# A small transformer on eight cores: the front part written out in small steps per engine with named banks, and 12 products of zeros instead of 9

## The chip, the cores and the metric

The program runs on all 8 NeuronCores of one Trainium2 chip (trn2), in two dies of four cores. Each core computes its own 128 tokens and nothing is exchanged between cores. The metric is the device time of the slowest core in microseconds (us), lower is better.

## The reference, cut to what matters

```python
x = layernorm(x + attention0(x))      # relu(q.k/4 + 0.1), causal, rows divided by their sum; 16 heads of 16
x = layernorm(x + ffn0(x))            # input and hidden go through a Hadamard transform with random signs
x = layernorm(x + attention1(x))      # 32 query heads, 8 key heads of 64, rms norm, rope, window of 64, softmax
x = layernorm(x + ffn1(x))            # silu(gate) * up, hidden 1024
```

`x` is 2 x 512 x 256, all float32. A core needs 64 tokens ahead of its own 128 (`NA` = 192 tokens, the halo and its own) because of the window of the second attention, and all 512 positions up to its last token as keys of the first one (`TT` = 4 tiles of 128 keys).

## The kernel before, in words

Five engine programs run side by side and are tied by semaphores. TensorE (PE) writes into eight PSUM banks. A step calls `claim`, which takes a bank and waits until every earlier reader of it has emptied it; the readers (`take`) are VectorE (DVE) and ScalarE (ACT). Banks 6 and 7 hold sums over many steps; the others come from a ring 0 to 5 in turn. One list, `STEPS`, sets the order of all engines: each engine walks through it and does its own part of every step (`do[step]`), so the order of PE, ACT, DVE and GpSimd (POOL) is the same by construction.

The part of the program that matters here, called the front below, goes up to the Hadamard products:

- `warm`: 9 products of zeros into bank 6 while the first inputs are loaded, so that PE has been active before the real work.
- `qk0`: queries (192 columns) and keys (512 columns) of the first attention, in two halves m of 8 heads and two halves kb of the contraction; all four outputs for kb = 0 (input `first_0`), then all four for kb = 1 (`first_1`). DVE and ACT copy them out; the queries are multiplied by `parity`, a part of the input `early`.
- `scores0(m, kb)`: products of a key tile with the queries, one bank for each of four groups g of heads. DVE and ACT each apply the relu to two of the four (L839, L706). For kb = 3 a mask is first written into the banks with a product (L381). For kb = 2 the halo's columns are masked by POOL afterwards (L1023, semaphore `masked`).
- `v0`: the values. `pv0(m, kb)`: weights times values, summed over kb in bank 6 + m (L404). The order of kb in `scores0` is 2, 3, 0, 1.
- POOL's `tree_piece` (L1012): 12 additions and subtractions of 128 x 512 on the weights of the down projection (input `down0`), a Hadamard transform in three levels n of four pieces. In the order before POOL first does the mask of m = 0, then 5 pieces, then the mask of m = 1, then 7 pieces. PE's `prep_down(0)` (L472) waits for all 12 (`tree_done`).
- `turn0`, `at0`, `wo0`: the sums of a half m are turned, divided by the row sums on DVE, turned back, copied by ACT and multiplied by the output weights (L417, L424, L436), onto residual rows that ACT has written with `seed` (L682).
- `ln_stats` and `ln_rows`: the layernorm: DVE statistics, the power of -1/2 on POOL (L1028), rows on DVE (L864). Four more products of zeros stand behind it on PE. `xt`: transposes (L446), copied out with signs (L725, L873). `hada`: two outputs of two products each (L463, L464), copied out (L747, L880), input of the first `ffn` (L486).
- `prep_down(c)`, `sign_down(c)`, `scale_down(c)`: four parts of the down weights on PE, ACT (L741) and POOL (L1037).

Behind the front come the first ffn, the second attention (with its own per-engine tables of steps and named banks) and the last ffn. The SyncE (SP) queue issues all loads in one order: `first` in two halves, `early`, `w_vo`, `down0`, `later`, `x_rows` and the later weights.

## Time and profile before

| | us |
|---|---|
| median of 2 runs | 127.2 (127.13 to 127.28) |
| profiled execution, its own time | 127.26 |
| its span, slowest core (core 4) | 125.5 |
| shortest span of a core (core 7) | 122.7 |
| PE busy on core 4 | 109.0 (87%) |
| DVE, ACT, POOL busy on core 4 | 59.2, 53.8, 41.8 |

The span goes from the first to the last instruction of a core; 127.26 - 125.5 = 1.76 us lie around it. "Busy" of PE counts matmuls that are pipelined. The chain of waits is the work that ended last, followed back step by step. In it "issue" is time in which an engine waited for nothing that the profile shows. A float32 product is recorded as two matmuls, so a row with x2 is one product of the code.

### The profile page before, as it was taken

How to read it: one execution, taken by the hardware profiler on the slowest of the kernel's cores; microseconds unless marked ns; L12 is line 12 of the kernel's file. 1: busy time of each engine (PE TensorE's matmuls, PEld its weight loads, DVE VectorE, ACT ScalarE, POOL GpSimd, SP SyncE). 2: the span in 40 equal slices, each digit the busy share in tenths (PEclk: the TensorE clock that was granted, in tenths of full speed). 3: DMA queues.
4: the chain of work that ended last, by engine and by line, in shares of the span. 5: the costliest groups of instructions: out<-in, count | busy, mean ns of one | idle time of the engine just before them, and what ended most of it. 6: DMA issues, size and time to landing. Idle time of an engine off the chain costs nothing.

```text
span 125.5 us, 2652 instructions; the slowest of 8 cores (122.7 to 125.5 us)
## 1 busy us (share of the span) xinstructions
PE 109.0 (87%) x992; PEld 79.4 (63%) x992; DVE 59.2 (47%) x200; ACT 53.8 (43%) x156; POOL 41.8 (33%) x49
## 2 busy tenths in 40 slices
PE   6499996898978699999999997978999989689960
PEld 2165562445444389997799876656777767299930
DVE  6003525546123612444429878888789620421231
ACT  4001544645127573124224333877787966122100
POOL 0000099399910924000122395855243000100000
PEclk9967999999999999999999999999999999999996
DMA  2899999999989971000000000000000000000001
GB/s 29 210 267 311 321 306 347 342 343 321 353 326 337 340 298 47 8 3 0 0 0 0 0 5 0 0 5 0 8 3 0 5 0 0 0 0 8 0 0 42
DMA packets 2461, 14.38 MB, mean 115 GB/s; under 512 B 272, under 2 KB 528, under 8 KB 1296
## 3 DMA queue, kind: packets, MB, share of 16 engines
q1 hardware_dynamic: 2448, 14.21, 34.9%
q8 instruction: 8, 0.13, 0.4%
q14 instruction: 5, 0.04, 0.1%
HBM read 14.08 MB, written 0.13 MB: 113 GB/s over the span
## 4 chain that ended last, share of the span: by engine, by line
PE 66%; issue 14%; DVE 8%; DMA 5%; ACT 3%; POOL 1%; POOLq 0%; DVEq 0%; ACTq 0%
PE psum L486 8%; PE psum L519 6%; PE psum L387 5%; PE psum L618 5%; DMA x_t_and_w_qk<-in_first 5%; PE psum L580 4%; PE psum L356 4%; PE psum L472 3%; PE psum L369 3%; PE psum L544 3%; PE psum L404 3%; PE psum L505 3%; DVE scores_bounded L964 3%; PE psum L497 2%; PE psum L603 2%
## 5 line engine op out<-in xcount | busy, mean ns | idle before, releaser
L1028 POOL TENSOR_TENSOR ln_rstd<-ln_var_eps,minus_half 128x1 f32<-128x1 f32 x6 | 3.3, 551 | 46.2 <-DVE ln_var_eps L859 46.2
L1012 POOL TENSOR_TENSOR down_tree<-down_tree 128x512 f32<-128x512 f32 x12 | 14.9, 1269 | 0.2
L780 ACT ACTIVATE probs<-scores_bounded,minus_max 128x128 f32<-128x128 f32 x32 | 12.4, 390 | 2.4 <-DVE minus_max L964 2.4
L1059 POOL TENSOR_TENSOR rms_inverse_q<-sums_q,minus_half 128x4 f32<-128x4 f32 x8 | 8.7, 1089 | 8.8 <-DVE sums_q L955 8.8
L486 PE MATMUL psum<-x_t_hadamard,ug 128*128 128x192 f32 x64 | 11.4, 326 | 0.0
L486 PEld LDWEIGHTS psum<-x_t_hadamard,ug 128*128 128x128 f32 x64 | 10.7, 190 | 0.7 <-issue 0.4
L706 ACT ACTIVATE weights_t<-psum,minus_threshold 128x384 f32<-128x384 f32 (+1 forms) x16 | 8.0, 550 | 7.5 <-PE psum L387 7.5
L839 DVE TENSOR_SCALAR weights_t<-psum 128x384 f32<-128x384 f32 (+1 forms) x16 | 7.6, 519 | 7.1 <-PE psum L387 7.0
L964 DVE CUSTOM_DVE_ANT_0 scores_bounded<-psum,tables,rms_inverse_q 128x128 f32<-128x128 f32 x32 | 9.3, 347 | 3.3 <-PE psum L580 3.3
L618 PE MATMUL psum<-w_out,out_t 128*128 128x256 f32 x32 | 8.2, 389 | 0.6 <-ACT out_t L795 0.5
L486 PEld LDWEIGHTS psum<-x_t_layer,ug 128*128 128x128 f32 x64 | 8.0, 192 | 0.9 <-ACT x_t_layer L727 0.6
L486 PE MATMUL psum<-x_t_layer,ug 128*128 128x128 f32 x64 | 8.2, 276 | 0.4 <-ACT x_t_layer L727 0.4
L387 PE MATMUL psum<-q_t_by_parity,k_t 32*128 32x384 f32 (+1 forms) x64 | 7.0, 504 | 1.7 <-DVE weights_t L839 1.7
L519 PE MATMUL psum<-x_t_layer,w_q 128*128 128x128 f32 x64 | 8.5, 281 | 0.0
L1023 POOL TENSOR_TENSOR weights_t<-weights_t,early_constants 128x512 f32<-128x512 f32 x2 | 2.5, 1267 | 16.7 <-ACT weights_t L706 14.6
L519 PEld LDWEIGHTS psum<-x_t_layer,w_q 128*128 128x128 f32 x64 | 7.7, 191 | 0.4 <-issue 0.2
L857 DVE BATCH_NORM_STATS2 ln_stats<-psum 128x6 f32<-128x256 f32 x6 | 2.6, 430 | 10.6 <-PE psum L618 5.2
L889 DVE SCALAR_TENSOR_TENSOR hidden<-psum,later_constants,silu_gate 128x192 f32<-128x192 f32 x8 | 3.3, 417 | 8.8 <-ACT silu_gate L757 8.8
L580 PE MATMUL psum<-k_t,roped_q 32*64 32x128 f32 x256 | 5.6, 280 | 1.9 <-DVE minus_max L964 1.7
L757 ACT ACTIVATE silu_gate<-psum,later_constants 128x192 f32<-128x192 f32 x8 | 3.4, 421 | 8.7 <-PE psum L486 8.7
L339 PE MATMUL psum<-zeros 128*128 128x512 bf16 x18 | 5.8, 472 | 1.0 <-DVE zeros L984 1.0
L618 PEld LDWEIGHTS psum<-w_out,out_t 128*128 128x128 f32 x32 | 5.6, 190 | 1.6 <-ACT out_t L795 1.0
(119 smaller groups left out, 209.2 us busy)
## 6 DMA issues: line engine op xcount, KB each, us to landing
ug<-in_ug SPq DMA_DIRECT2D x2, 1024.0 KB, 16.0
w_q<-in_w_q SPq DMA_DIRECT2D x2, 1024.0 KB, 24.5
w_out<-in_wout SPq DMA_DIRECT2D x1, 2048.0 KB, 31.5
ug<-in_ug SPq DMA_DIRECT2D x1, 2048.0 KB, 12.6
x_t_and_w_qk<-in_first SPq DMA_DIRECT2D x2, 512.0 KB, 6.6
down_tree<-in_down SPq DMA_DIRECT2D x1, 1024.0 KB, 12.7
w_kv<-in_w_kv SPq DMA_DIRECT2D x1, 1024.0 KB, 20.0
down<-in_down SPq DMA_DIRECT2D x1, 1024.0 KB, 32.1
```

Of the source, the lines that this page charges most:

```text
L339: mm = nc.tensor.matmul(o, zeros[:], zeros[:].rearrange("p (a n) -> p a n", a=1).to_broadcast([P, 4, P]), start=True, stop=True)
L387: nc.tensor.matmul(o[:, 0:2 * n], k0t[r, m, kb * P:(kb + 1) * P], q0t[r, m, :, NA - n:NA], start=kb < TT - 1, stop=True, skip_group_check= ...
L486: mm = nc.tensor.matmul(o[:, (1 - u) * wide:(2 - u) * wide], ug[:, kb, n, u, :], x[:, kb, a0:NA], start=kb == 0, stop=kb == KB - 1)
L519: mm = nc.tensor.matmul(o[:, z * OWN:(z + 1) * OWN], w_q1[:, u, kb, z, :], x2[:, kb, HALO:NA], start=kb == 0, stop=kb == KB - 1)
L580: mm = nc.tensor.matmul(o[qb * WIN:(qb + 1) * WIN, 0:P], qt[g, u, z, qb * WIN:(qb + 1) * WIN], kt[g, u // 4, z, qb * WIN:qb * WIN + P], st ...
L618: mm = nc.tensor.matmul(o[:, 0:C], a1[:, v % 2, b * n + g, :], wout[:, 2 * u + b, :], start=False, stop=u == NU - 1 and b == 1, skip_group ...
L706: nc.scalar.activation(wt[:, m, kb, g, :, NA - n:NA], o[:, 0:2 * n].rearrange("p (a q) -> p a q", a=2), ACT.Relu, bias=bias0[:]).then_inc( ...
L780: e = nc.scalar.activation(pr[:, u % 3, r, :], sm[:, u % 3, r, :], ACT.Exp, bias=negm[:, u, r:r + 1], scale=-1.0, accum_out=psum1[:, u, r: ...
L839: nc.vector.tensor_scalar(wt[:, m, kb, g, :, NA - n:NA], o[:, 0:2 * n].rearrange("p (a q) -> p a q", a=2), -ATTN_THRESHOLD, 0.0, ALU.add, ...
L964: nc.vector.tensor_tensor_reduce(sm[:, u % 3, r, :], o[:, 0:P], near, rq[:, u, r:r + 1], 3e38, ALU.add, ALU.min, negm[:, u, r:r + 1]).then ...
L1012: nc.gpsimd.tensor_tensor(o[:, :, z, :, cols], a[:, :, 0, :, cols], a[:, :, 1, :, cols], ALU.subtract if z else ALU.add).then_inc(tree_don ...
L1059: nc.gpsimd.tensor_tensor(rq[:, u, :], ss_q[:, u, :], half[:, 0:4], ALU.pow).then_inc(rq_done, 1)
```

## The change

The front becomes one step, `("front",)`. Each engine has a table of its own (`FRONT_TENSOR`, `FRONT_SCALAR`, `FRONT_VECTOR`, `FRONT_GPSIMD`) and walks through that. The bank of each output is named in `FRONT_BANKS`; the ring for what follows runs 2, 3, 1, 0, 5, 4. `scores0`, `v0`, `pv0` waits are written per step: `pv0` waits for its half of the values and for all four groups of weights. The first products of zeros are 12, the four behind the layernorm are gone.

```diff
+FRONT_BANKS = {
+    "q0": (4, 4),
+    "k0": (5, 3),
...
+RING = (2, 3, 1, 0, 5, 4)
+PV_ORDER = (0, 1, 2, 3)
+FRONT_TENSOR = (
+    ("k0", 0, 0), ("q0", 0, 0), ("k0", 0, 1), ("q0", 0, 1), ("k0", 1, 0), ("scores0", 0, 0), ("q0", 1, 0),
...
-WARM = (9, 5, 4)
+WARM = (12, 5)
...
-    s = [("warm", WARM[0], 6), ("qk0",), ("scores0", 0, 2), ("v0", 0), ("scores0", 0, 3), ("v0", 1), ("scores0", 0, 0),
...
+    s = [("warm", WARM[0], 6), ("front",), ("seed", 1, 1), ("seed", 1, 0)]
...
+            def qk0(which, m, kb):
+
+                load_wait(pe, f"first_{kb}")
+                if kb == 0:
+                    acc[which, m] = claim((which, m), FRONT_BANKS[which][m])
...
-                banks = [claim(("scores0", m, kb, g)) for g in range(4)]
+                banks = [claim(("scores0", m, kb, g), FRONT_BANKS["scores0"][m][kb][g]) for g in range(4)]
...
-                emptied(pe, ("scores0", m, kb, 2), ("scores0", m, kb, 3))
+                emptied(pe, ("v0", kb // 2), *[("scores0", m, kb, g) for g in range(4)])
...
-                    for _ in range(5 if args[0] == 0 else len(pieces)):
-                        tree_piece(*pieces.pop(0))
+            def front():
+                for step, *i in FRONT_GPSIMD:
+                    in_front[step](*i)
```

POOL's order. In the program before, the mask of m = 0 (L1023, `weights_t<-weights_t,early_constants`) stands ahead of all tree pieces (L1012):

```order
L1023 TENSOR_TENSOR weights_t<-weights_t,early_constants 128x8x64
L1012 TENSOR_TENSOR down_tree<-down_tree 128x4x128 x4
L1012 TENSOR_TENSOR down_tree<-down_tree 128x2x2x128
L1023 TENSOR_TENSOR weights_t<-weights_t,early_constants 128x8x64
L1012 TENSOR_TENSOR down_tree<-down_tree 128x2x2x128 x3
L1012 TENSOR_TENSOR down_tree<-down_tree 128x4x128 x4
L1028 TENSOR_TENSOR ln_rstd<-ln_var_eps,minus_half 128x1 x2
L1037 TENSOR_TENSOR down_folded<-down_folded,later_constants 128x512 x4
```

In the changed program, where the tree is L1067, the mask L1075, the power L1080 and the scaling L1089:

```order
L1067 TENSOR_TENSOR down_tree<-down_tree 128x4x128 x4
L1067 TENSOR_TENSOR down_tree<-down_tree 128x2x2x128 x2
L1075 TENSOR_TENSOR weights_t<-weights_t,early_constants 128x8x64
L1067 TENSOR_TENSOR down_tree<-down_tree 128x2x2x128 x2
L1067 TENSOR_TENSOR down_tree<-down_tree 128x4x128 x2
L1075 TENSOR_TENSOR weights_t<-weights_t,early_constants 128x8x64
L1067 TENSOR_TENSOR down_tree<-down_tree 128x4x128 x2
L1089 TENSOR_TENSOR down_folded<-down_folded,later_constants 128x512
L1080 TENSOR_TENSOR ln_rstd<-ln_var_eps,minus_half 128x1 x2
L1089 TENSOR_TENSOR down_folded<-down_folded,later_constants 128x512 x3
```

Six pieces now stand ahead of the first mask and ten ahead of the second; two are left behind it, and one scaling stands ahead of the two powers.

PE's order at the start, before (L351 queries, L356 keys, L387 scores, L369 values):

```order
L339 MATMUL psum<-zeros 128x512 x9
L351 MATMUL psum<-x_t_and_w_qk 128x192
L356 MATMUL psum<-x_t_and_w_qk 128x512
L351 MATMUL psum<-x_t_and_w_qk 128x192
L356 MATMUL psum<-x_t_and_w_qk 128x512
L351 MATMUL psum<-x_t_and_w_qk 128x192
L356 MATMUL psum<-x_t_and_w_qk 128x512
L351 MATMUL psum<-x_t_and_w_qk 128x192
L356 MATMUL psum<-x_t_and_w_qk 128x512
L387 MATMUL psum<-q_t_by_parity,k_t 128x384 x4
L369 MATMUL psum<-w_vo,x_t_and_w_qk 128x256 x4
```

and in the changed program (L389 queries and keys, L417 scores, L400 values):

```order
L375 MATMUL psum<-zeros 128x512 x12
L389 MATMUL psum<-x_t_and_w_qk 128x512
L389 MATMUL psum<-x_t_and_w_qk 128x192
L389 MATMUL psum<-x_t_and_w_qk 128x512
L389 MATMUL psum<-x_t_and_w_qk 128x192
L389 MATMUL psum<-x_t_and_w_qk 128x512
L417 MATMUL psum<-q_t_by_parity,k_t 128x384 x4
L389 MATMUL psum<-x_t_and_w_qk 128x192 x2
L389 MATMUL psum<-x_t_and_w_qk 128x512
L417 MATMUL psum<-q_t_by_parity,k_t 128x384 x4
L400 MATMUL psum<-w_vo,x_t_and_w_qk 128x256 x4
```

The half m = 0 is finished first, and the first scores stand ahead of three of the four products of m = 1.

PE's order behind the last sums of weights times values, before (L472 down weights, L417 and L424/L425 the two turnings, L436 output weights, L446 transposes of the rows):

```order
L404 MATMUL psum<-weights_t,v_and_ones 32x128 x8
L472 MATMUL psum<-down_tree,later_constants 128x512
L417 MATMUL psum<-early_constants,out_sums_t 128x128 x4
L436 MATMUL psum<-w_vo,out_t 128x256
L472 MATMUL psum<-down_tree,later_constants 128x512
L424 MATMUL psum<-early_constants,out_rows 128x64
L425 MATMUL psum<-early_constants,out_rows 128x128
L436 MATMUL psum<-w_vo,out_t 128x256 x2
L339 MATMUL psum<-zeros 128x512 x4
L446 MATMUL psum<-early_constants,x_rows 128x128 x2
L446 MATMUL psum<-early_constants,x_rows 128x64 x2
L472 MATMUL psum<-down_tree,later_constants 128x512
```

and in the changed program (L432 sums, L446 and L453/L454 the turnings, L512 down weights, L470 output weights, L480 transposes of the rows):

```order
L432 MATMUL psum<-weights_t,v_and_ones 32x128 x8
L446 MATMUL psum<-early_constants,out_sums_t 128x128 x8
L512 MATMUL psum<-down_tree,later_constants 128x512
L453 MATMUL psum<-early_constants,out_rows 128x64
L454 MATMUL psum<-early_constants,out_rows 128x128
L453 MATMUL psum<-early_constants,out_rows 128x64
L454 MATMUL psum<-early_constants,out_rows 128x128
L470 MATMUL psum<-w_vo,out_t 128x256 x4
L512 MATMUL psum<-down_tree,later_constants 128x512 x2
L480 MATMUL psum<-early_constants,x_rows 128x64 x2
L480 MATMUL psum<-early_constants,x_rows 128x128 x2
L512 MATMUL psum<-down_tree,later_constants 128x512
```

Both halves' turnings and all four output products now stand behind the last sums, with the first part of the down weights behind the turnings; the last part stands ahead of the Hadamard products and not behind them.

## Rows read from the trace of the kernel before

**Rows 1.** Spans and mean granted TensorE clock of two cores.
```profile
core 0: 123.6 us, clock 0.991
core 4: 125.5 us, clock 0.978
```

**Rows 2.** Chain of waits of core 4, front: start us, us, what.
```profile
13.21 0.86 PE psum L387 x8
...
20.48 0.35 issue
...
23.81 0.79 PE psum L404 x16
...
30.31 0.60 PE psum L417 x4
...
33.86 0.57 PE psum L404 x16
34.43 0.74 issue
35.17 1.10 PE psum L472 x2
...
36.70 0.43 PE psum L436 x2
...
37.99 0.20 PE psum L424
...
38.87 0.71 PE psum L436 x2
...
39.60 0.44 DVE ln_stats L857
...
40.52 0.55 POOL ln_rstd L1028
...
41.85 0.56 DVE x_rows L864
...
42.45 0.34 PE psum L446 x2
...
43.84 0.33 PE psum L463 x2
...
45.14 0.86 PE psum L472 x2
46.00 3.90 PE psum L486 x24
```

**Rows 3.** Busy time by stretch, core 4: PE, PEld, DVE, ACT, POOL, PEclk, DMA share, GB/s.
```profile
6.50:9.00 2.50, 2.48 (x7) 1.64 (x8) 0.00 (x0) 0.00 (x0) 0.00 (x0) 0.65 0.91 244
```

**Rows 4.** Timeline of PE, core 0: start us, us, instruction.
```profile
11.41 0.93 PE L387 MATMUL psum<-q_t_by_parity,k_t 32*128 32x384 f32 x8
```

**Rows 5.** The first input on core 4: its two issues, and from issue to landing.
```profile
L642 SPq DMA_DIRECT2D x_t_and_w_qk<-in_first x2: 376/406/435, 0.7 to 1.2; - x2
DMA to landing us min/median/max: 5.7/6.6/7.4
```

**Rows 6.** Timeline of DVE, core 4: in brackets the idle time and what ended it.
```profile
9.92 0.23 DVE L990 COPY v_and_ones<-early_constants 128x64 f32<-128x64 f32 x1 [6.84 <-DMA early_constants<-in_early]
```

**Rows 7.** Timeline of POOL, core 4, second mask and the last seven pieces.
```profile
25.07 1.27 POOL L1023 TENSOR_TENSOR weights_t<-weights_t,early_constants 128x512 f32<-128x512 f32 x1 [2.09 <-DVE weights_t L839]
26.30 8.76 POOL L1012 TENSOR_TENSOR down_tree<-down_tree 128x512 f32<-128x512 f32 x7
```

**Rows 8.** The tree's input on core 4: its issue, and from issue to landing.
```profile
L642 SPq DMA_DIRECT2D down_tree<-in_down x1: 935/935/935, 2.9 to 2.9; - x1
DMA to landing us min/median/max: 12.7/12.7/12.7
```

**Rows 9.** Timeline of POOL, core 0, the first five pieces.
```profile
15.37 6.29 POOL L1012 TENSOR_TENSOR down_tree<-down_tree 128x512 f32<-128x512 f32 x5 [0.38 <-DMA down_tree<-in_down]
```

**Rows 10.** Costliest groups of the page: busy, mean ns, idle before and its releaser.
```profile
L387 PE MATMUL psum<-q_t_by_parity,k_t 32*128 32x384 f32 (+1 forms) x64 | 7.0, 504 | 1.7 <-DVE weights_t L839 1.7
```

More of the change, by code:

```diff
@@ new lines, in relu, with out_sums @@
+            def relu(m, kb, g):
+                act.wait_ge(bias_set, 1)
+                n = NA if kb < TT - 1 else OWN
+                o, done = take(act, ("scores0", m, kb, g))
+                nc.scalar.activation(wt[:, m, kb, g, :, NA - n:NA], o[:, 0:2 * n].rearrange("p (a q) -> p a q", a=2),
+                                     ACT.Relu, bias=bias0[:]).then_inc(done, 1)
+            def out_sums(m):
+                o, done = take(act, ("pv0", m))
+                nc.scalar.copy(osb[:, m, :, :], o[:, 0:2 * NA].rearrange("p (i q) -> p i q", i=2)).then_inc(done, 1)
@@ L980, in attn1, with front @@
                     in_pass[step](i)
[L982 to L983 removed]
+            in_front = dict(constants=constants, k0=k0, q0=q0, v0=v0, relu=relu, turn0=turn0, ln_stats=ln_stats, ln_rows=ln_rows,
+                            xt_first=lambda w: xt(1, w), hada=hada)
+            def front():
+                for step, *i in FRONT_VECTOR:
+                    in_front[step](*i)
+            do = dict(front=front, ln_stats=ln_stats, ln_rows=ln_rows, xt=xt, ffn=ffn, rope_tables=rope_tables, attn1=attn1)
             nc.vector.memset(zeros[:], 0.0).then_inc(zeros_set, 1)
@@ L1069, in _, with front @@
             pool.wait_ge(half_set, 1)
-            pieces = [(n, piece) for n in range(3) for piece in range(4)]
-            do = dict(scores0=scores0, ln_stats=ln_stats, scale_down=scale_down, attn1=attn1)
+            in_front = dict(tree_piece=tree_piece, mask_halo=mask_halo, ln_stats=ln_stats, scale_down=scale_down)
+            def front():
+                for step, *i in FRONT_GPSIMD:
+                    in_front[step](*i)
+            do = dict(front=front, ln_stats=ln_stats, attn1=attn1)
             for step, *args in STEPS:
```

233 lines of the change are left out of this document (120 added, 113 removed), and 7 rows, old and new, of tables (FRONT_TENSOR, s).

## The prediction

> **What bounds the kernel now.** I read the spans of the cores first, because the slowest one is the metric. Core 4 takes 125.5 us, core 0 only 123.6 us [rows 1]. The two run the same program, so something early must differ. The chain of waits of core 4 [rows 2] shows where the front spends its time: nearly every row is PE, the first scores start at 13.2, the last product of weights times values ends at 34.43, and the first ffn starts at 46.00. The reader should see three things there.
>
> First, the start. On core 0 the first scores run at 11.41 [rows 4], on core 4 1.8 us later, though both wait for the same input. The busy time by stretch names the reason: between 6.5 and 9.0 core 4 had a granted clock of 0.65, a mix of the two levels 1.2 and 2.4 GHz [rows 3]. Ahead of it PE had had no work, between the nine products of zeros and the first input.
>
> Second, at 34.43 PE waits 0.74 us and then does a part of the down weights (1.10 us), though the turning behind it is on the path. The POOL timeline explains it: the seven tree pieces end at 26.30 + 8.76 = 35.06, and that part needs all twelve [rows 7]. Between its fifth piece and the second mask POOL was idle for 2.09 us.
>
> Third, from 34.43 to 46.00 there is a serial tail of 11.57 us: turning, output product, layernorm, transposes, Hadamard.
>
> **The change part by part, on core 4.** I place the first ffn anew, since everything behind it runs as before: its steps and banks are the same but for the ring's order. From 46.00 to the end of the span are 79.5 us.
>
> *The start.* Three more products of zeros shorten the idle time before the first input, which lands at 0.7 + 5.7 = 6.4 [rows 5]. Their cost is nothing where the input lands later than they end. On a core whose input lands earlier they can hold PE for a few tenths, on cores that are not the slowest. The gain is between 0 (the clock falls anyway) and 1.8 us (core 4 becomes as core 0). Then two waits are new. Keys and queries of m = 0 for both kb now come first, and the second half of the input lands at 1.2 + 7.4 = 8.6, while PE would be there at 6.5 + 0.86 + 0.33 = 7.7: 0.9 us. The queries need `early`, which DVE sees at 9.92 [rows 6]; behind its three constants (0.5) and the multiplication (0.6) the first scores start at 11.0, while PE has run dry at 10.6: 0.4 us. Queued behind that wait is all of PE, with three products of m = 1 that could have run.
>
> *The middle, by PE.* With core 0's start (11.41) and core 4's stretch from the first scores to the last product, 34.43 - 13.21 = 21.2, PE would end the middle at 32.6. Moved out of it behind the end are a turning (0.60), its turning back (0.5) and an output product (0.6): -1.7. New are the waits of 1.3. That gives 32.2 if no old stall goes. PE's waits for relus before scores were 1.7 us [rows 10]; named banks and other work in between can take away all of that: 30.5. So PE alone allows 30.5 to 32.2.
>
> *The middle, by POOL.* The second mask now stands behind ten pieces. The tree's input lands at 2.9 + 12.7 = 15.6 [rows 8]; that POOL starts at once there is seen on core 0, whose first piece waited for just that and began at 15.37 [rows 9]. A piece takes 8.76 / 7 = 1.25 us, a mask 1.27. Ten pieces and two masks end at 15.6 + 15.05 = 30.65. The first mask ends at 24.4 and may hold PE for up to 1 us, which costs nothing beside the later wait. Behind the second mask PE has two products of sums left, 0.79 and 0.57 [rows 2]: the middle ends at 32.05. This is inside what PE allows, 30.5 to 32.2. I take POOL's 32.05, because it is a chain of full engine time behind a landing that no new order moves. Against 34.43 this is -2.4 us. It also means that a slow clock at the start costs little on top, since PE would wait for POOL.
>
> *The tree.* Its end is two pieces later, 33.15. The first part of the down weights now stands behind two turnings, at 32.05 + 1.2 = 33.25: the wait of 0.74 and the part ahead of the turning are gone.
>
> *The tail.* From the end of the middle, by [rows 2]: two turnings 1.20; a part of the down weights 0.86 (under it and the turnings lie DVE's divisions); the first turning back 0.47; from the second to the output product behind ACT's copy 38.87 - 37.99 = 0.88; three output products 0.43 + 0.43 + 0.73; statistics until the power 40.52 - 39.60 = 0.92; power 0.55 and hand-over 0.05; rows 0.60; transposes 0.34; the last part of the down weights 0.86; four Hadamard products at 0.33, 1.32; the copy of the last one, which before lay under a part of the down weights, 0.4. Sum 10.04 us, where it was 11.57: -1.5 us. The two middle parts of the down weights fill PE while the layernorm runs, where four products of zeros stood; they cost nothing as long as they end before the rows do (1.72 against 2.1). The scaling ahead of the powers on POOL delays only the first power.
>
> *Sum.* First ffn at 32.05 + 10.05 = 42.1, that is 3.9 us earlier. Span 42.1 + 79.5 = 121.6. With 127.26 - 125.5 = 1.76 around it: 123.4 us. The profiled execution's 127.26 and the median 127.2 are the same for this purpose.
>
> *Weighed against the Trainium skill.* The page "TensorE: Matmul & The Clock Gate", Part 4 (PE-mode transpose), says that transposes don't count as PE activity for the clock. By that rule the eight transposes at the start of the tail, behind a wait, speak against this change; what it would cost is the third rival. The page "Advanced Engine Details and Errata", section Network/Comms, gives 50 to 100 ns for a sequencer's read of a semaphore. A sum step now waits on five semaphores, not two; three more reads in eight steps would be an estimated 1.2 to 2.4 us by that page.
>
> **The rivals.**
>
> *Waits of PE's sequencer (8%).* The chain has 0.35 us of "issue" at 20.48, between a finished relu and the scores that wait for four banks [rows 2]. If each of the 16 steps of scores and sums paid that, PE would need 5.6 us more: 30.5 + 5.6 = 36.1 at the end of the middle, first ffn at 46.1, time 127.4, no change; with half of them 124.6. For it: more waits per step. Against: where PE is busy ahead of a step, the waits seem to be read in its shadow: the product at 45.14 ends at 46.00, where the first ffn begins [rows 2], though that step waits on four semaphores and more.
>
> *The tail does not shorten (7%).* If transposes, copies and parts of the down weights collide so that the tail keeps 11.57 us, the first ffn starts at 43.6 and the time is 124.9.
>
> *The clock falls once in the tail (8%).* PE waits for the second mask up to 1.3 us and then has transposes. On core 4 the lower level at the start cost 1.8 us. The same in the tail gives 125.2. Against: core 0's mean granted clock of 0.991 [rows 1] leaves room for only some 2 us at the lower level in its whole span, though its PE waits for relus and for the layernorm too.
>
> *Slower (3%).* The clock stays low through the whole tail and all PE steps in it are on the path: 1.2 + 0.86 + 1.35 + 1.6 + 0.34 + 0.86 + 1.32 = 7.5 us double. That is 130.9 us. It decides from 3.9 us lost on, so from about half of the tail at the lower level. Its place is behind the second mask wait, where four products of zeros no longer help. For it: PE idles behind the relus, the mask and the layernorm. Against: the down weights' parts fill more time than the zeros did.
>
> *The input of the tree lands earlier or everything is tighter (6%).* A landing as early as PE's bound allows gives the middle's end at 30.5, but the tree then holds the first part of the down weights at about 32; the time is near 122.
>
> **How the numbers follow.** My forecast, POOL bounding the middle and the shorter tail, has 68%, at 123.4 us. Faster by over 2% is under 124.7 us (2% is about what a measurement of this kernel can tell from no change). The forecast, the early case and half of the sequencer case lie there: 0.78. Within 2%: the tail and clock cases and the other half of the sequencer case, 0.19. Slower: 0.03. The range goes from 122.4 (the early case, a bit of stall less) to 125.3 (the clock falls once).
>
> **What would show it.** In the new profile: granted clock 1.00 from the first input on; POOL's first piece at the landing of its input, near 15.5, and then no idle time until both masks are done; PE waiting for POOL's mask ahead of its last two sums; last sum at 32; first part of the down weights with little wait; 10 us from there to the first ffn, at 42; unchanged length behind it. I would be wrong if PE comes to the second mask after POOL has long finished it, if "issue" rows grow in the chain, or if the part behind the front gets longer.

## The result, and the profile after

| us | before | changed |
|---|---|---|
| median of all runs, measured side by side | 128.79 (of 10) | 124.92 (of 11) |
| undisturbed runs | 127.11 to 129.02 | 123.56 to 125.3 |
| their median | 127.98 (of 8) | 124.86 (of 10) |
| profiled execution, its own time | 127.26 | 125.86 |
| its span, slowest core | 125.5 (core 4) | 124.1 (core 6) |
| first ffn of that core | 46.00 | 41.94 |
| from there to the end of the span | 79.5 | 82.2 |

The ratio is 0.9745, with a 95% interval of 0.9679 to 0.981: a gain of 1.9 to 3.2%, too near to 2% for a verdict. Executions in which a whole die ran slower (here 138.71, and before 142.36 and 142.82 us) are left out of every comparison, and the others are called undisturbed. The forecast was 123.4 us. The front gave what was forecast, 4.1 us where 3.9 were expected, and 2.7 us of it went away again behind the front. Both numbers take the 46.00 of the chain of waits [rows 2]. In the timeline the first ffn of core 4 starts at 45.84; with that, the front gave 3.9 us and 2.5 us went away.

The spans of all cores come first, since the slowest one counts:

```profile
core 0: 122.2 us, clock 0.986
...
core 2: 120.3 us, clock 0.992
...
core 6: 124.1 us, clock 0.971
```

Core 6 stands where core 4 stood [rows 1]. Its timeline of PE at the start answers to [rows 3, 4]; in brackets are the idle time ahead and what ended it.

```profile
0.99 4.32 PE L375 MATMUL psum<-zeros 128*128 128x512 bf16 x12 [0.99 <-DVE zeros L1048]
5.15 1.35 PE L389 MATMUL psum<-x_t_and_w_qk 128*128 128x512 f32 x4
8.12 2.31 PE L389 MATMUL psum<-x_t_and_w_qk 128*128 128x512 f32 x6 [1.62 <-DMA x_t_and_w_qk<-in_first]
10.35 0.93 PE L417 MATMUL psum<-q_t_by_parity,k_t 32*128 32x384 f32 x8
```

The zeros now end at the first input, and the wait for the second half of the input is there (1.62 us, forecast 0.9). The first scores start at 10.35. On core 1, where the input lands later, the forecast's second wait, for the queries that DVE writes, is there too:

```profile
11.74 0.93 PE L417 MATMUL psum<-q_t_by_parity,k_t 32*128 32x384 f32 x8 [0.47 <-DVE q_t_by_parity L881]
```

The busy time by stretch of core 6 says that the clock held (in each row the granted clock stands third from the end, here 1.00, where [rows 3] has 0.65):

```profile
6.50:9.00 2.50, 0.89 (x2) 0.49 (x3) 0.00 (x0) 0.00 (x0) 0.00 (x0) 1.00 0.94 221
```

POOL's timeline, against [rows 7, 9]:

```profile
15.15 7.53 POOL L1067 TENSOR_TENSOR down_tree<-down_tree 128x512 f32<-128x512 f32 x6 [14.31 <-DMA down_tree<-in_down]
22.64 1.27 POOL L1075 TENSOR_TENSOR weights_t<-weights_t,early_constants 128x512 f32<-128x512 f32 x1
23.86 5.09 POOL L1067 TENSOR_TENSOR down_tree<-down_tree 128x512 f32<-128x512 f32 x4
28.91 1.26 POOL L1075 TENSOR_TENSOR weights_t<-weights_t,early_constants 128x512 f32<-128x512 f32 x1
30.13 2.52 POOL L1067 TENSOR_TENSOR down_tree<-down_tree 128x512 f32<-128x512 f32 x2
```

Only the first of these rows has an idle time. From the landing on, POOL is one block until the tree is done, and the hole of 2.09 us of [rows 7] is gone. PE feels it in its own timeline, ahead of the last two sums:

```profile
30.32 1.29 PE L432 MATMUL psum<-weights_t,v_and_ones 128*32 128x192 f32 x32 [1.14 <-POOL weights_t L1075]
```

The page's costliest groups say the same of the whole front. The scores' wait for relus, 1.7 us in [rows 10], is 0.2; the sums' wait for POOL's mask is 1.9:

```profile
L432 PE MATMUL psum<-weights_t,v_and_ones 128*32 128x192 f32 (+1 forms) x128 | 6.0, 317 | 1.9 <-POOL weights_t L1075 1.9
...
L417 PE MATMUL psum<-q_t_by_parity,k_t 32*128 32x384 f32 (+1 forms) x64 | 7.0, 505 | 0.2 <-issue 0.2
```

The chain of waits (start us, us, what), against [rows 2]:

```profile
2.69 12.32 DMA down_tree<-in_down
...
28.95 1.23 POOL weights_t L1075
30.18 0.14 issue
30.32 1.29 PE psum L432 x32
31.61 0.59 PE psum L446 x4
...
32.86 0.99 PE psum L512 x2
...
34.80 1.98 PE psum L470 x8
...
37.73 0.57 POOL ln_rstd L1080
...
39.35 0.86 PE psum L512 x2
...
41.55 0.34 ACT x_t_hadamard L790
41.89 0.04 issue
41.94 4.17 PE psum L526 x24
```

Before, the front's chain was nearly all PE. Now it is one DMA, then POOL, then the tail: 10.33 us from 31.61 to 41.94, where it was 11.57. So the front's end hangs on one number, the landing of the tree's input. It lands between 12.9 and 15.2 us on the eight cores, and on every one of them the first ffn starts 26.9 to 27.0 us later, from 39.8 to 42.1.

The start of the kernel before has to be read again here, since core 4 was not alone. On core 3, whose span is 125.3 us, the products of the start took as long as on core 4 (1.91 us for a product of keys, 1.02 on core 0), though its row says a granted clock of 1.00:

```profile
7.38 1.91 PE L356 MATMUL psum<-x_t_and_w_qk 128*128 128x512 f32 x2
6.00:9.00 3.00, 2.42 (x4) 1.47 (x5) 0.00 (x0) 0.00 (x0) 0.00 (x0) 1.00 1.01 273
```

Its first scores start at 13.22, and core 1 has such products too (first scores at 12.74). So three of eight cores started slowly, and the granted clock of the rows shows it on one. At the start the lengths of the products have to be read beside it. In the changed kernel's profile they are short on all eight cores.

What is lost lies in the second attention. The busy time of core 6 by stretch:

```profile
74.00:80.00 6.00, 5.06 (x84) 3.42 (x84) 5.18 (x29) 4.60 (x19) 4.51 (x4) 1.00 0.01 3
80.00:84.00 4.00, 3.19 (x48) 2.60 (x50) 3.40 (x17) 3.15 (x15) 1.48 (x2) 0.84 0.00 0
84.00:88.00 4.00, 4.00 (x54) 3.34 (x51) 2.14 (x12) 1.73 (x6) 0.96 (x2) 0.50 0.02 6
88.00:92.00 4.00, 4.00 (x51) 3.45 (x51) 2.33 (x12) 2.56 (x11) 1.41 (x2) 0.81 0.01 2
```

A clock of 0.50 is the lower level, 1.2 GHz. Ahead of the fall PE does scores, sums of 4 columns and transposes, and waits twice for DVE's row maxima:

```profile
74.54 0.70 PE L620 MATMUL psum<-k_t,roped_q 32*64 32x128 f32 x32 [0.85 <-DVE minus_max L1022]
...
80.49 0.70 PE L620 MATMUL psum<-k_t,roped_q 32*64 32x128 f32 x32 [0.89 <-DVE minus_max L1022]
...
83.43 1.98 PE L643 MATMUL psum<-probs_t,v_rows 128*64 128x128 f32 x16 [0.18 <-issue]
```

From the first ffn to the end of the span the changed kernel takes 79.6 or 79.7 us on core 2, 80.9 or 81.0 on cores 0, 1, 3, 4 and 7, and 82.1 or 82.2 on cores 5 and 6. The mean granted clock between 80 and 90 us goes with it: 1.00, 0.83, 0.66. In the profile of before that part takes 79.5 to 79.7 on all cores, though PE waits at the same steps (core 4, the second of its two waits):

```profile
84.28 0.70 PE L580 MATMUL psum<-k_t,roped_q 32*64 32x128 f32 x32 [0.89 <-DVE minus_max L964]
```

### The profile page after: what moved, and what is told of

Same layout as the page of the kernel before. It is cut to its first block, busy times and chain, and to the rows that moved or that the text cites. A ratio compares the mean times of both kernels' runs of the same rounds, so it can differ in the third digit from the quotient of the medians.

```text
span 124.1 us, 2682 instructions; the slowest of 8 cores (120.3 to 124.1 us)
## 1 busy us (share of the span) xinstructions
PE 109.9 (89%) x991; PEld 81.4 (66%) x991; DVE 59.2 (48%) x200; ACT 54.1 (44%) x156; POOL 41.8 (34%) x49
## 4 chain that ended last, share of the span: by engine, by line
PE 52%; issue 15%; POOL 11%; DMA 10%; DVE 5%; ACT 3%; SPq 1%; POOLq 1%; DVEq 0%; ACTq 0%
DMA down_tree<-in_down 10%; PE psum L526 9%; POOL down_tree L1067 9%; PE psum L559 7%; PE psum L658 5%; PE psum L620 5%; PE psum L584 3%; PE psum L643 3%; PE psum L545 3%; DVE scores_bounded L1022 3%; PE psum L629 2%; PE psum L537 2%; PE psum L572 2%; POOL weights_t L1075 2%; PE psum L470 2%
## 5 line engine op out<-in xcount | busy, mean ns | idle before, releaser
L1067 POOL TENSOR_TENSOR down_tree<-down_tree 128x512 f32<-128x512 f32 x12 | 15.0, 1275 | 14.5 <-DMA down_tree<-in_down 14.3
L1080 POOL TENSOR_TENSOR ln_rstd<-ln_var_eps,minus_half 128x1 f32<-128x1 f32 x6 | 3.3, 552 | 43.0 <-DVE ln_var_eps L917 42.9
L559 PE MATMUL psum<-x_t_layer,w_q 128*128 128x128 f32 x64 | 9.4, 299 | 0.0
L559 PEld LDWEIGHTS psum<-x_t_layer,w_q 128*128 128x128 f32 x64 | 8.5, 209 | 0.4 <-issue 0.2
L432 PE MATMUL psum<-weights_t,v_and_ones 128*32 128x192 f32 (+1 forms) x128 | 6.0, 317 | 1.9 <-POOL weights_t L1075 1.9
L620 PE MATMUL psum<-k_t,roped_q 32*64 32x128 f32 x256 | 6.1, 304 | 1.7 <-DVE minus_max L1022 1.7
L417 PE MATMUL psum<-q_t_by_parity,k_t 32*128 32x384 f32 (+1 forms) x64 | 7.0, 505 | 0.2 <-issue 0.2
L831 ACT COPY probs_t<-psum 128x512 f32<-128x512 f32 x8 | 4.7, 586 | 5.3 <-PE psum L629 5.2
L389 PE MATMUL psum<-x_t_and_w_qk 128*128 128x512 f32 (+1 forms) x16 | 5.4, 472 | 1.6 <-DMA x_t_and_w_qk<-in_first 1.6
```

Of the source, the lines that this page charges most:

```text
L417: nc.tensor.matmul(o[:, 0:2 * n], k0t[r, m, kb * P:(kb + 1) * P], q0t[r, m, :, NA - n:NA], start=kb < TT - 1, stop=True, skip_group_check= ...
L432: mm = nc.tensor.matmul(o[32 * h4:32 * h4 + 32, i * NA + a0:(i + 1) * NA], vaug[:, kb, 2 * HG * m + HG * i + h4, :], wt[:, m, kb, 2 * i + ...
L559: mm = nc.tensor.matmul(o[:, z * OWN:(z + 1) * OWN], w_q1[:, u, kb, z, :], x2[:, kb, HALO:NA], start=kb == 0, stop=kb == KB - 1)
L620: mm = nc.tensor.matmul(o[qb * WIN:(qb + 1) * WIN, 0:P], qt[g, u, z, qb * WIN:(qb + 1) * WIN], kt[g, u // 4, z, qb * WIN:qb * WIN + P], st ...
L1067: nc.gpsimd.tensor_tensor(o[:, :, z, :, cols], a[:, :, 0, :, cols], a[:, :, 1, :, cols], ALU.subtract if z else ALU.add).then_inc(tree_don ...
```

## The experiments

The theory from here on: the front is bound by POOL behind the landing of its input, and the time above the forecast is the clock's fall in the second attention. The rivals: PE's sequencer or the start still costs in the front; the mask's place in POOL is what counts, not the tree; the spread is chance of the runs.

### 1. Nine zeros

```diff
-WARM = (12, 5)
+WARM = (9, 5)
```

> The changed kernel with 9 products of zeros at the start instead of 12. Theory (POOL's chain from the landing of the tree's input to the second mask bounds the front, so a slow start of PE is waited off there): the first ffn starts at the same distance, about 26.8 us, behind the landing of down_tree on every core, also on cores whose queries and keys run at the lower clock level; time within 0.5 us of the changed kernel. Rival (the three extra products bring a good part of the gain, by holding the clock over the start): cores with a low clock at the start begin the first ffn up to 1.8 us later, and the time goes up by 1 to 1.8 us.

Measured: 125.11 us (124.54 to 125.49), ratio 0.9821 [0.9776, 0.9866]. On seven cores the first ffn stands 26.8 to 27.0 us behind the landing, as with twelve zeros. Two cores lost over a microsecond at the start. Core 6 shows it in the granted clock, as core 4 of before had, and core 2 only in its products, which took 5.01 us where core 0 of the changed kernel took 3.50 for the same ten (the row of core 6, then the timeline of core 2):

```profile
6.00:9.00 3.00, 2.35 (x5) 1.42 (x6) 0.46 (x3) 0.00 (x0) 0.00 (x0) 0.78 0.98 345
6.45 5.01 PE L389 MATMUL psum<-x_t_and_w_qk 128*128 128x512 f32 x10 [1.44 <-DMA x_t_and_w_qk<-in_first]
```

The scores start at 11.8 on core 6 and at 11.7 on core 2. On core 6, where the tree's input lands at 13.5, the ffn stands 27.7 us behind the landing; on core 2, where it lands at 15.5, it stands 26.9 us behind, as on the cores with a quick start. So in this front three zeros are worth 0.8 us on a core that starts slowly with an early landing, and nothing on the others: POOL's chain swallows the rest.

### 2. POOL in its old order

The first mask ahead of the tree and the second behind five pieces, all else as changed.

```diff
 FRONT_GPSIMD = (
-    ("tree_piece", 0, 2), ("tree_piece", 0, 3), ("tree_piece", 0, 0), ("tree_piece", 0, 1), ("tree_piece", 1, 1),
-    ("tree_piece", 1, 3), ("mask_halo", 0), ("tree_piece", 1, 0), ("tree_piece", 1, 2), ("tree_piece", 2, 2),
-    ("tree_piece", 2, 3), ("mask_halo", 1), ("tree_piece", 2, 0), ("tree_piece", 2, 1), ("scale_down", 0),
+    ("mask_halo", 0), ("tree_piece", 0, 2), ("tree_piece", 0, 3), ("tree_piece", 0, 0), ("tree_piece", 0, 1),
+    ("tree_piece", 1, 1), ("mask_halo", 1), ("tree_piece", 1, 3), ("tree_piece", 1, 0), ("tree_piece", 1, 2),
+    ("tree_piece", 2, 2), ("tree_piece", 2, 3), ("tree_piece", 2, 0), ("tree_piece", 2, 1), ("scale_down", 0),
```

> The changed kernel with POOL's order of the kernel before: first mask, 5 pieces, second mask, 7 pieces. Theory (the order of the tree pieces carries the gain): the second mask waits for the last relus (about 26.9) and ends near 28.2, the last seven pieces end near 36.9, and the first part of the down weights, at 32.9 in the changed kernel, waits for them until 37.0; the first ffn starts near 46, and the time is about 4 us above the changed kernel, near that of the kernel before. Rival (order and banks on PE, ACT and DVE carry the gain, the tree is off the path): the mask wait goes away and the time falls by 1.1 us.

Measured: 131.36 us (130.76 to 132.11), ratio 1.031 [1.0203, 1.0416]. POOL waits for the relus of the first mask (its timeline, core 6):

```profile
17.69 1.26 POOL L1075 TENSOR_TENSOR weights_t<-weights_t,early_constants 128x512 f32<-128x512 f32 x1 [16.85 <-ACT weights_t L751]
...
27.42 8.73 POOL L1067 TENSOR_TENSOR down_tree<-down_tree 128x512 f32<-128x512 f32 x7
```

PE ends its sums at 29.1, sooner than in the changed kernel, and then stands in front of the tree (its timeline, then the busy time by stretch):

```profile
36.25 2.05 PE L512 MATMUL psum<-down_tree,later_constants 128*128 128x512 f32 x2 [5.59 <-issue]
```

```profile
30.00:45.00 15.00, 9.40 (x21) 5.32 (x22) 3.82 (x14) 3.33 (x8) 8.27 (x8) 0.66 0.97 334
```

The wait of 5.59 us is given to "issue", but what ended it is the tree's last piece, at 27.42 + 8.73 = 36.15. The loss is larger than I had expected, because the clock fell in this hole on all eight cores (0.66 in 30 to 45). The ffn starts 33.9 to 35.9 us behind the landing. Two readings: the new front needs POOL's new order, since its other steps alone were ready sooner on PE and still made the kernel slower; and the rival that the clock falls in the tail did come true behind PE's hole of 5.59 us. What the run does not show is the worth of POOL's order in the old front. The new order of PE does the scores that POOL has to mask third, not first, so the old order of POOL holds the tree longer here than it did before, where core 4 had:

```profile
15.46 1.27 POOL L1023 TENSOR_TENSOR weights_t<-weights_t,early_constants 128x512 f32<-128x512 f32 x1 [14.62 <-ACT weights_t L706]
```

There the tree began at 16.68, 1.1 us behind its landing; here it begins at 18.91. The two orders fit each other, and their parts of the gain cannot be taken apart by this run.

### 3. The second mask one piece sooner

```diff
-    ("tree_piece", 2, 3), ("mask_halo", 1), ("tree_piece", 2, 0), ("tree_piece", 2, 1), ("scale_down", 0),
+    ("mask_halo", 1), ("tree_piece", 2, 3), ("tree_piece", 2, 0), ("tree_piece", 2, 1), ("scale_down", 0),
```

> The changed kernel with POOL's second mask one tree piece earlier. On core 6 of the profiled changed kernel PE is free for the masked sums at 29.2 and waits until 30.3. Theory (two ends of the same POOL chain hold the front: the mask, and behind it the end of the tree): the masked sums start 1.1 us sooner, but the tree still ends 17.5 us behind the landing, the first part of the down weights starts as late as before, and the first ffn moves by less than 0.3 us. Rival (the mask alone bounds): the first ffn and the time come 1.1 us earlier.

Measured: 124.11, 124.17 and 125.06 us, ratio 0.9764 [0.9658, 0.987], the same as the changed kernel. The last sum comes 1.1 us sooner behind the landing, and the first part of the down weights does not move, since it waits for the end of the tree. Seven cores start the ffn 26.9 to 27.2 us behind the landing. Core 3 does so 28.6 us behind it, with the clock at 0.89 in 30 to 45:

```profile
30.00:45.00 15.00, 13.39 (x52) 8.79 (x51) 5.24 (x18) 7.67 (x20) 7.27 (x8) 0.89 0.99 339
```

That is the forecast's third rival on one core of eight, at 1.7 us, behind a wait of 1.11 us for the tree. In this profile the part behind the front took 79.6 us on all cores.

### 4. All parts of the down weights behind the output products

```diff
-    ("turn0", 1), ("prep_down", 0), ("at0", 0), ("at0", 1), ("wo0", 0, 0), ("wo0", 0, 1), ("wo0", 1, 0),
-    ("wo0", 1, 1), ("prep_down", 1), ("prep_down", 2), ("xt_first", 0, 0), ("xt_first", 0, 1), ("xt_first", 1, 1),
+    ("turn0", 1), ("at0", 0), ("at0", 1), ("wo0", 0, 0), ("wo0", 0, 1), ("wo0", 1, 0),
+    ("wo0", 1, 1), ("prep_down", 0), ("prep_down", 1), ("prep_down", 2), ("xt_first", 0, 0), ("xt_first", 0, 1), ("xt_first", 1, 1),
```

with the second mask sooner as in experiment 3, and ACT's and POOL's shares of these parts moved to match.

> As the kernel with the second mask sooner, and in addition the first part of the down weights stands behind the four output products on PE, its scaling on POOL behind the two powers, and ACT copies the transposes before the third sign step. Theory (nothing of POOL's chain but the masks is then on the path): first ffn at about 25.7 us behind the landing of down_tree, 1.1 us less than in the changed kernel, time 1.1 us less. Rival (the layernorm's gap is already full, so the moved part costs what it saves): no change against the changed kernel.

Measured: 123.46 us (123.29 to 125.06), ratio 0.9678 [0.9637, 0.9719]. Where the input lands late (13.8 us and later) the ffn starts 26.2 us behind it, 0.7 us sooner than in the changed kernel; I had expected 1.1. The difference is that PE now waits for DVE's divisions, which the first part had covered (core 4):

```profile
32.88 0.24 PE L453 MATMUL psum<-early_constants,out_rows 64*128 64x64 f32 x1 [0.45 <-DVE out_rows L907]
...
33.71 0.24 PE L453 MATMUL psum<-early_constants,out_rows 64*128 64x64 f32 x1 [0.32 <-DVE out_rows L907]
```

Where it lands early, PE's own work sets the ffn, no earlier than 39.8. Three cores fell in the second attention (rest 80.9, 81.3, 81.4).

### 5. The thin places of the second attention filled

Three products of zeros go into a free bank where PE waits for the row maxima, at two places. They add work and remove none.

```diff
-    ("q1", 5), ("scores1", 0), ("sums_q", 2), ("sums_k", 1), ("scores1", 1), ("q1", 6), ("sums_q", 3), ("v1", 0),
-    ("scores1", 2), ("turn_p", 0), ("sums_q", 4), ("scores1", 3), ("spread_k", 1), ("turn_p", 1), ("sums_q", 5),
+    ("q1", 5), ("scores1", 0), ("sums_q", 2), ("sums_k", 1), ("warm", 3), ("scores1", 1), ("q1", 6), ("sums_q", 3), ("v1", 0),
+    ("scores1", 2), ("turn_p", 0), ("sums_q", 4), ("warm", 3), ("scores1", 3), ("spread_k", 1), ("turn_p", 1), ("sums_q", 5),
```

> The changed kernel with three bf16 products of zeros at each of two places of the second attention where PE waits for the bounds on DVE (ahead of the second and the fourth scores, in bank 0, which is free by then). Theory (behind the front the changed kernel is the old one; its part there grows from 79.6 to 80.9 or 82.1 us only on cores whose clock falls after that thin stretch): no core shows a granted clock below 1.00 between 75 and 95 us, the part behind the start of the first ffn is 79.6 us on every core, and the timed runs gather near 123.5 us instead of 123.6 to 125.3. Rival (the fall has another cause, or the zeros stand on the path): the clock falls as before, or the part behind grows by 0.3 to 1.3 us on every core.

Measured: 123.62 us (123.29 to 124.12), ratio 0.9672 [0.9582, 0.9761]. The timeline of PE on core 6, at the places shown above:

```profile
73.58 0.82 PE L375 MATMUL psum<-zeros 128*128 128x512 bf16 x3
74.50 0.70 PE L620 MATMUL psum<-k_t,roped_q 32*64 32x128 f32 x32
...
79.53 0.81 PE L375 MATMUL psum<-zeros 128*128 128x512 bf16 x3
80.45 0.70 PE L620 MATMUL psum<-k_t,roped_q 32*64 32x128 f32 x32
...
83.39 1.09 PE L643 MATMUL psum<-probs_t,v_rows 128*64 128x128 f32 x16 [0.39 <-ACT probs_t L831]
```

The scores start where they did (74.50 against 74.54, 80.45 against 80.49), so the zeros cost nothing: they lie in time in which PE waited. The product behind them takes 1.09 us, not 1.98. The busy time of the same core by stretch:

```profile
80.00:84.00 4.00, 3.36 (x56) 2.43 (x56) 3.61 (x18) 3.16 (x15) 1.73 (x2) 1.00 0.00 0
84.00:88.00 4.00, 3.86 (x92) 3.18 (x88) 2.80 (x14) 3.16 (x13) 0.71 (x2) 1.00 0.02 6
```

The part behind the front takes 79.6 or 79.7 us on all eight cores, and the slowest span is 121.5 us, where the forecast had 121.6. With nothing changed but the fill, the forecast's number comes back. The times alone would not carry this, since 123.62 and 124.92 come from two measurements and the intervals of the two ratios overlap. The cores of the timed runs do. In the four runs with the fill no core has a mean granted clock under 0.990. In the 17 undisturbed executions of the changed kernel (this measurement's and that of experiment 7) 56 of 136 have 0.987 or less, and the slowest core is one of them in all but the two quickest executions, 123.56 and 123.97 us. Which part of the stretch makes the clock fall, the waits or the kind of products between them, no run separates: the fill takes the waits away and adds wide products at once.

### 6. Filled, with other fronts

Three more kernels have the same fill or the same later weights. The first of them is experiment 4 with the fill:

> The kernel with the down weights later and the products of zeros in the second attention. Theory: the two gains add, 0.7 us at the front and no fall behind it: first ffn at 26.2 us behind the landing of down_tree where that lands late, 79.6 us behind it, time 122.6 to 123.0 us. Rival (PE's denser work brings another fall, in the layernorm's gap or later): time as without the zeros, 123.3 to 123.9.

Measured: 122.63, 123.46 and 124.76 us, ratio 0.9614 [0.9487, 0.9741]. The part behind the front is 79.6 to 79.7 us on all cores, and the ffn stands 26.1 to 26.3 us behind a late landing. The middle one of the three is the median of experiment 4, so the runs show no gain from the fill here. In the profile core 3 had lost the clock at the start (0.78, first scores at 13.3, ffn at 43.3) in spite of twelve zeros, and it is the slowest core of that execution, 124.76 us. For the other runs there is no trace.

The second is experiment 4 with the tree's input loaded in two halves, each level of the first six pieces waiting for its own half only:

```diff
-            load(tree[:, 0], "down0", dram["down0"])
+            for part in (1, 0):
+                load(tree[:, 0, :, part * P:(part + 1) * P], f"down0_{part}", dram["down0"][:, :, part * P:(part + 1) * P])
...
-                    load_wait(pool, "down0")
+                    load_wait(pool, f"down0_{piece // 2}")
```

> The kernel with the down weights later, and the tree's input is loaded in two halves of its columns, each with its own semaphore, so that POOL starts with the half that lands first. Theory (POOL's chain begins at the landing): POOL's first piece begins about 1.5 us sooner (half of 1 MB at some 330 GB/s), the second mask ends 1.5 us sooner on cores with a late landing, and the first ffn starts there up to 1.4 us sooner, until PE itself bounds the front; time down by about 1 us. Rival (rows of 512 bytes load slower, or the second half is late for the third piece): no gain or a loss.

Measured: 123.31 to 125.44 us, median 124.28, ratio 0.9685 [0.957, 0.98]. POOL starts at 11.0 to 14.2, but the ffn does not follow: 39.1 to 41.9. It now stands some 30 us behind the first scores on every core, so PE bounds. Cores 2, 5 and 6 fell in the second attention (rest 81.0 to 81.3).

The third has all four edits: the mask sooner, the down weights later, the halves, the fill:

> Down weights later, tree's input in halves, and the products of zeros in the second attention, together. Theory (PE's own chain from the first scores, 30.2 us long, now bounds the front on all cores, and no clock falls behind it): first ffn at 39 to 42 us, 79.6 us behind it, time 122.3 to 123.3, below every other kernel here. Rival (halves of the input gain nothing once PE bounds): the same as the kernel with later weights and fill, 122.6 to 123.5.

Measured: 122.76 to 123.92 us, median 123.2, ratio 0.9638 [0.9561, 0.9716], the best kernel of this study, 0.4 us under experiment 5 and within its interval. POOL waits for relus now, not for its input (core 2):

```profile
11.33 7.52 POOL L1068 TENSOR_TENSOR down_tree<-down_tree 128x512 f32<-128x512 f32 x6 [10.49 <-DMA down_tree<-in_down]
...
26.06 1.27 POOL L1076 TENSOR_TENSOR weights_t<-weights_t,early_constants 128x512 f32<-128x512 f32 x1 [2.15 <-ACT weights_t L752]
```

The part behind the front is 79.6 to 79.7 us on all cores of this profile. In the two slowest of the timed runs, 123.69 and 123.92, the slowest core has a mean granted clock of 0.977 all the same, and no trace says where. The next limit is PE from the first scores on, and these wait for the first two inputs.

### 7. The changed kernel again

> The changed kernel once more, beside its filled version on the same chip. Theory (its excess over 123.4 is the clock fall behind the front): most runs at 124.3 to 125.3, the lowest near 123.5; in the profile every core without a fall has 79.6 us behind the first ffn, every core with one 80.9 or more. Rival (the excess lies in the front): cores without a fall also exceed 27.2 us from the tree input's landing to the first ffn.

Measured: 125.39 us (123.97 to 126.29), ratio 0.9782 [0.9686, 0.9877]. All eight cores start the ffn 26.8 or 26.9 us behind landings of 12.5 to 15.6. One core fell, core 6 (rest 81.3, clock 0.83 in 70 to 80), the others take 79.6 or 79.7. It was not the slowest; that was core 0 with the latest landing, 15.6, at 122.2 us. So the time of one execution hangs on two draws, the latest landing and whether a late core also falls. Of the changed kernel's undisturbed executions in both measurements 14 of 17 are at or above 124.3 us; the lowest are 123.56 and 123.97.

### 8. The same fill in the kernel before

> The kernel before with the same six products of zeros at the same two places. Theory (the same thin stretch makes part of its runs 128.6 to 129.0 instead of 127.1): its runs gather near 127.1 us. Rival (the spread of the kernel before has another source): runs at 128.6 and above stay as frequent as before.

Measured: one undisturbed run of six, 127.22 us. This says nothing, and a second measurement was made:

> The kernel before with the six products of zeros, once more, since all but one run of the first try fell on a disturbed die. Theory (the thin stretch costs the kernel before too, in about half of its runs): undisturbed runs gather at 127.1 to 127.6, none at 128.3 to 129.3 where the kernel before has more than half. Rival: its undisturbed runs spread as those of the kernel before.

Measured: 127.3 us (median of the undisturbed runs). Ten of these eleven lie between 126.61 and 127.66, the last is 128.87. The kernel before, beside it, had 7 runs at or under 127.82 and 9 from 128.54 to 131.27, with a median of 128.59. The ratio on record, 0.9966 [0.9921, 1.001], compares with only eight of these 16, two of the nine among them. In the filled kernel's profile the part behind the front takes 79.5 us on all eight cores. So the fall is not new with the change: the fill takes 1.3 us off the kernel before as well, and experiment 9 shows the fall in a trace with the old front. Over all measurements 28 of 49 undisturbed runs of the kernel before lie above 128.2 us. The two runs first shown were not among them, and the profile of before has no fall. Filled against filled, the change is worth 123.62 / 127.3 = 0.971, that is 2.9%, though from two measurements; the forecast was 123.4 / 127.2 = 0.970.

### 9. Twelve zeros in the kernel before

```diff
-WARM = (9, 5, 4)
+WARM = (12, 5, 4)
```

> The kernel before with 12 products of zeros at the start instead of 9, nothing else. Theory (on the slowest core of the kernel before the start at the lower clock level is on the path; three more products hold the clock over it): no core shows a clock below 1.00 between 6 and 12 us, its first scores start at 11.5 on cores with a late input instead of 13.1, the slowest core's first ffn starts near 44.2 instead of 45.8, and the lowest runs come down from 127.2 to about 125.6. Rival (the start at the low level has another cause, or its cost is waited off at the tree's end): spans as before, lowest runs at 127.1.

Measured: 127.04 us (126.31 to 128.36, twelve runs). The trace shows what was expected of the front: no core has long products or a low clock at the start (core 0 below), the first scores start at 10.0 to 11.9, the ffn at 42.5 to 44.4, where core 4 of before had 45.84 in the same view.

```profile
6.00:9.00 3.00, 3.00 (x12) 1.96 (x11) 0.00 (x0) 0.00 (x0) 0.00 (x0) 1.00 0.91 200
...
84.00:88.00 4.00, 3.48 (x52) 2.66 (x50) 2.19 (x7) 2.71 (x10) 1.43 (x2) 0.62 0.01 2
```

The time followed in part. The lowest run is 126.31, where 125.6 was expected, and the second row says why in that execution, the profiled one: core 0 falls there, takes 80.8 us behind the front, and is the slowest at 124.5; without falls core 7 would be, at 124.0. The ratio on record, 1.0007 [0.9955, 1.0059], compares these twelve with only the six quickest runs of the kernel before beside them (125.97 to 127.46). Nine more lie at 128.51 to 131.16. With them the kernel before has a median of 128.55, and the three zeros are worth 1.5 us. One of the twelve lies above 128.2, as one of the filled kernel's eleven did. So either edit alone takes the upper group of the kernel before nearly away, which fits a time that needs both a slow start and a fall on one core. The sums agree: 124.0 + 1.3 + 1.76 = 127.1 is the median here, and 125.5 + 1.3 + 1.76 = 128.6 is where the upper group of before begins. That is argued from sums; no trace of the kernel before shows both losses on one core, and two falls on a core that started quickly would give about as much.

For the change this means that three zeros were worth 1.5 us in the old front and next to nothing in the new one (experiment 1), where POOL's chain hides a slow start. A part of what the change gains could be had in the old front by the zeros alone.

## Why the prediction was right or wrong

**The start: right in kind, and as worthless on the path as argued.** The clock held on the eight cores of the changed kernel's profile. Two cores started slowly with nine zeros (experiment 1), three in the kernel before, and one with twelve (core 3 of the later weights with the fill), so three zeros make the loss rarer and don't exclude it. The forecast took core 4 for the one slow core, because it read the granted clock of the rows alone. The wait for the second half of the input was 1.62 us on core 6, not 0.9, and the scores still started at 10.35, before the 11.41 that the forecast had placed the middle on: the first half had landed by 5.15, not 6.4, and no wait for `early` was in the way. Core 1 has both waits, and its scores start at 11.74.

**The middle: right.** POOL's chain was forecast to end its second mask at 30.65 and did at 30.18, with a landing at 15.0 instead of 15.6. The middle ended at 31.61 (forecast 32.05). PE's waits before scores went from 1.7 to 0.2 us and turned into a wait for POOL. Experiment 2 shows that the new front can't do without POOL's new order: with the old one all other steps of the change make the kernel slower, by 3%. What the forecast missed here is that the mask was only half of POOL's hold. Experiment 3 let the mask go sooner and gained nothing, because the end of the tree, 2.5 us later, held the first part of the down weights. The forecast had both at nearly the same place (33.15 and 33.25) and didn't say that the second stands right behind the first.

**The tail: right.** 10.33 us for a forecast of 10.04, where it was 11.57. That the first ffn came so near to the forecast (41.94 for 42.1) is in part luck: the tree's input landed 0.6 us sooner than assumed, and the way from there was 26.9 us, not the 26.5 of the forecast's own terms.

**"Everything behind it runs as before": this step failed.** It took 79.5 us from the one profile of before and put it behind the new front as a constant. On the slowest core it was 82.2. The steps are indeed the same, and their durations at the upper clock are too (experiment 5: 79.6 on every core). But the second attention has a place where PE waits twice for DVE between small steps, and behind it the clock falls on some cores in some executions, which costs 1.3 us or 2.6 in the changed kernel's profile. The forecast named a longer part behind the front as a sign that it was wrong, but gave it no mechanism and no price: all its rivals lay in the front. The trace of before has the same waits at the same steps, 0.86 and 0.89 us at 78.3 and 84.3 on core 4. The profile of before had no fall there, and one execution without a loss doesn't say that there is none in others. Worked again with one fall, 123.4 + 1.3 = 124.7 lies beside the median of 124.92; with two, 123.4 + 2.6 = 126.0 beside the profiled 125.86.

**The time before was itself a favourable one.** 127.2 us was the median of two runs, and the profiled one, 127.26 us, had no fall. Of the eight undisturbed runs of the longer measurement four lie at 128.67 to 129.02, and their median is 127.98. Both kernels lose time behind the front, so the ratio, 0.9745, is nearer to the forecast's 0.970 than the times are.

**The rivals.** The waits of PE's sequencer did not grow: the chain has no "issue" above 0.14 us between POOL's mask and the first turning, and the scores' idle time shrank to 0.2 us in 64 products. The Trainium skill, "Advanced Engine Details and Errata", section Network/Comms, has 50 to 100 ns for a read of a semaphore; my estimate of 1.2 to 2.4 us from it doesn't show, as the reads of a sum step probably lie beside products that still run. The tail kept none of its old length. A fall of the clock in the tail was real but rare: none on the eight cores of the changed kernel in two profiles, one in experiment 3 at 1.7 us. The rule of the Trainium skill's page "TensorE: Matmul & The Clock Gate", Part 4 (PE-mode transpose), that transposes don't count as activity, is neither confirmed nor refuted there: eight transposes behind a wait of 1.14 us left the clock at 1.00 on core 6. A slip of the forecast's sums changes nothing else: the case "slower" is said to begin at 3.9 us lost, but 123.4 + 3.9 = 127.3 is no change, and 2% above 127.2 needs 6.3 us.

**Open.** Whether the change makes the fall in the second attention more frequent, or only more visible. The cores of the timed runs speak against its new steps as the cause: with the old front and twelve zeros (experiment 9) 42 of 96 have a mean granted clock of 0.987 or less, with the changed kernel 56 of 136. With the old front and nine zeros it is 90 of 328, some of them slow starts. A mean over a span doesn't say where the clock fell, and why nine zeros should go with fewer falls is not known. That a quick core of before could fall and stay hidden, since the spans lay between 122.7 and 125.5, is argued and not shown. What decides whether a core falls in a given execution is also open: core 0 and core 2 of the changed kernel had the same busy time in 74 to 80 (5.11 of 6 us), and core 0 fell.

## What to carry to other kernels

When a term of the sum is "the rest as before", look in that rest for places where the engine waits repeatedly between small steps, and give a fall of the clock there a chance and a price, whether or not the one profile at hand shows it. Cover such places with products into a free bank inside a wait that exists anyway; here that took the falls away in every profile, at no cost. And when several engines are freed at once, take each of the waits that end together as the bound in turn: moving one of them alone (the mask) gave nothing, moving what stood behind it (the down weights) gave 0.7 us.

## What the hardware showed that was not expected

- The clock falls after stretches in which PE was busy for 5.06 of 6 us and no single wait was longer than 0.9 us, and it costs 1.3 us once (79.6 to 80.9) or 2.6 over two stretches (82.2). A single fall that lay in 70 to 80 cost 1.7 or 1.8 us in other executions (81.3 and 81.4). Six products of zeros, in time that was idle, removed it on all cores of the three filled versions of the changed kernel (79.6 or 79.7 us) and of the filled kernel before (79.5).
- At the start a granted clock of 1.00 can stand beside products of double length: 1.91 us against 1.02 on core 3 of the kernel before, with a span 1.7 us longer than core 0's.
- With one and the same program the tree's input landed between 12.5 and 15.6 us in two profiles of the changed kernel, depending on the core and the execution. A front that is bound by a landing takes this spread over unchanged: the first ffn stood 26.8 to 27.0 us behind it on every core.
- A piece of the tree took 7.53 / 6 = 1.26 us beside relus of DVE and ACT and 8.76 / 7 = 1.25 before. POOL's additions kept their pace in both.
